# Router weights spread over the partitions by DMA and multiplied with the turned h

### What does this kernel compute?

```python
rw = _gating(hidden_states, sim_matrix, gates).reshape(b, t, E)          # E = 16
q = jnp.einsum('btc,ech,bte->bth', hidden_states, q_proj, rw)
k = jnp.einsum('btc,ech,bte->bth', hidden_states, k_proj, rw)
v = jnp.einsum('btc,ech,bte->bth', hidden_states, v_proj, rw)
scores = jnp.einsum('bqh,bkh->bqk', q, k) * scale
scores = jnp.where(causal[None], scores, -jnp.inf)
attn = jax.nn.softmax(scores, axis=-1)
ao = jnp.einsum('bqk,bkh->bqh', attn, v)
out = jnp.einsum('bth,ehc,bte->btc', ao, o_proj, rw)
```

```python
x = x + tanh(g_xattn[0]) * L0_xattn(layernorm(x), ctx, ctx)   # 16 heads
x = x + tanh(g_ffn[0]) * L0_ffn(layernorm(x))                 # 8 experts, top 2, capacity 1280
x = x + tanh(g_xattn[1]) * L1_xattn(layernorm(x), ctx, ctx)   # banded, 16 heads
x = x + tanh(g_ffn[1]) * L1_ffn(layernorm(x))                 # above
```

### What does the change do?

The products of h and the router weights are made after h has been turned. The router weights of a tile (128 tokens x 16 experts) are stored to a row of a DRAM tensor and read back into all 128 partitions, 8 KB in each; VectorE multiplies them with the turned h (hidden dimension on the partitions, tokens along the free dimension), the scale SHARE included, into `xs` in SBUF. `hres` now receives the turned h, copied by GpSimd from `hT`, which has two buffers. ScalarE and VectorE make the two f16 halves from SBUF and not from PSUM, and `turn_shares` is gone. E_LAG goes from 3 to 4, and the loops have one step more. On GpSimd the order of a step is root, residual and h, then the sum of the 16 outputs, then the norm and the fetch. The setup loads are issued by SyncE and ScalarE, and the large weights in 13 pieces between loads of the context.

```diff
 SATURATED = 16.635532
-E_LAG = 3
+E_LAG = 4
 SUM_LAG = 6
...
         expert_out = nc.dram_tensor("expert_rows", [ROWS, DM], F32, kind="Internal").ap()
+        rw_d = nc.dram_tensor("router_weights", [T, P * E1], F32, kind="Internal").ap()
...
         hn = sb("hn", [P, DM])
-        hT = sb("hT", [P, P])
+        hT = sb("hT", [P, 2, P])
...
         wo16 = sb("wo16", [P, 2, E1, DM], F16)
-        xs = part(0, E1, DM)
+        xs = part(0, E1, P)
+        rw_all = part(2, P, E1)
         xsT = sb("xsT", [P, 2, 2, E1, DM], F16)
...
                 sp.sem_inc(s, C)
-            for dst, src in LOADS:
+            sp.dma_start(xres[:, 0:4, :], x_d[:, 0:4, :]).then_inc(x_in, 16)
+            for dst, src in LOADS[0::2]:
                 sp.dma_start(dst, src).then_inc(loads, 16)
-            sp.dma_start(xres[:, 0:4, :], x_d[:, 0:4, :]).then_inc(x_in, 16)
...
             sp.dma_start(xres[:, 4:T, :], x_d[:, 4:T, :]).then_inc(x_in, 16)
-            for e3, w in enumerate((q_proj, k_proj, v_proj)):
-                sp.dma_start(wqkv[:, :, e3, :], w.rearrange("e c h -> c e h")).then_inc(w32_in, 16)
-            sp.dma_start(wo32, o_proj.rearrange("e h c -> h e c")).then_inc(w32_in, 16)
+
             h_rows_d = h_rows.rearrange("(k j p) d -> k p j d", j=2, p=P)
...
             LATE = 4
-            for k in range(LATE):
-                for j in range(2):
-                    load_ctx(None, 2 * k + 2 + j)
+            PIECES = [(wqkv[:, e:e + 4, t, :], w.rearrange("e c h -> c e h")[:, e:e + 4])
+                      for e in range(0, E1, 4) for t, w in enumerate((q_proj, k_proj, v_proj))]
+            PIECES.append((wo32, o_proj.rearrange("e h c -> h e c")))
+            for i in range(2 * LATE):
+                load_ctx(None, i + 2)
+                for dst, src in PIECES[2 * i:2 * i + 2]:
+                    sp.dma_start(dst, src).then_inc(w32_in, 16)
             with sp.Fori(LATE, T // 2 - 1) as k:
...
+            def weights_row(k, off):
+                if k is None:
+                    return rw_d[off:off + 1, :]
+                rows = rw_d.rearrange("(k j) w -> k j w", j=2)
+                return rows[bass.ds(k + off // 2, 1), off % 2, :]
+
+            def store_weights(k, off):
+
+                i = number(k, off)
+                after(sp, rw_s, i + 1)
+                sp.sem_inc(seen, 1)
+                sp.dma_start(weights_row(k, off).rearrange("o (p e) -> (o p) e", e=E1), tile(rw, k, off)).then_inc(rw_out, 16)
+
+            def spread_weights(k, off):
+
+                i = number(k, off)
+                after(sp, rw_out, i * 16 + 16)
+                sp.sem_inc(seen, 1)
+                after(sp, xs_s, i)
+                sp.sem_inc(seen, 1)
+                sp.dma_start(rw_all, weights_row(k, off).rearrange("o (p e) -> o p e", e=E1).broadcast_to([P, P, E1])).then_inc(rw_in, 16)
+
             def step(k, off):
+                if k is not None or 0 <= off - 2 < T:
+                    store_weights(k, off - 2)
                 if k is not None or 0 <= off + 3 < T:
                     load_ctx2(k, off + 3)
+                if k is not None or 0 <= off - 2 < T:
+                    spread_weights(k, off - 2)
                 if k is not None or 0 <= off - 7 < T:
...
                     pool.tensor_tensor(xt, xt, moen[:, :], ALU.add).then_inc(x2_s, 1)
+                if k is not None or 0 <= off - 1 < T:
+                    after(pool, hT_s, T + n)
+                    pool.sem_inc(taken, 1)
+                    pool.tensor_copy(tile(hres, k, off - 1), hT[:, (off - 1) % 2, :]).then_inc(h_kept, 1)
+
+            def step_late(k, off):
+                n = number(k, off)
                 if k is not None or 0 <= off < T:
-                    after(pool, h_norm, T + n + 1)
-                    pool.sem_inc(taken, 1)
-                    pool.tensor_copy(tile(hres, k, off), hn[:, :]).then_inc(h_kept, 1)
+                    after(pool, squares_s, n + 1)
+
+                    after(pool, lg_s, T + n)
+                    pool.tensor_tensor(norm[:, :], squares[:, :], powr[:, 0:1], ALU.pow).then_inc(norm_s, 1)
                 if k is not None or 0 <= off + 6 < T:
                     fetch(k, off + 6)
-                if k is not None or 0 <= off < T:
-                    after(pool, squares_s, n + 1)
-
-                    after(pool, lg_s, T + n)
-                    pool.tensor_tensor(norm[:, :], squares[:, :], powr[:, 0:1], ALU.pow).then_inc(norm_s, 1)
...
+                if k is not None or off <= T + 1:
+                    step(k, off)
                 if k is not None or 0 <= off - SUM_LAG < T:
                 if k is not None or off <= T + 1:
-                    step(k, off)
+                    step_late(k, off)
...
-                dve.wait_ge(w32_in, 64)
+                dve.wait_ge(w32_in, 208)
                 dve.tensor_reduce(widest[:, 0:1], wqkv, AX.XYZ, ALU.max, apply_absolute_value=True)
...
-            def weigh(k, off):
+            def make_shares(k, off):
                 i = number(k, off)
-                after(dve, xsT_p, i * 4)
+                after(dve, rw_in, i * 16 + 16)
                 after(dve, h_kept, T + i + 1)
-                dve.tensor_tensor(xs[:, :, :], tile(hres, k, off).unsqueeze(1).broadcast_to([P, E1, DM]),
-                                  tile(rw, k, off).unsqueeze(2).broadcast_to([P, E1, DM]), ALU.mult).then_inc(xs_s, 1)
+                after(dve, xsT_s, i * 4)
+                dve.scalar_tensor_tensor(xs, rw_all.rearrange("p t e -> p e t"), SHARE,
+                                         tile(hres, k, off).unsqueeze(1).broadcast_to([P, E1, P]), ALU.mult, ALU.mult).then_inc(xs_s, 1)
...
                 after(dve, xsT_s, i * 4 + c + 1)
-                dve.scalar_tensor_tensor(xsT[:, buffer, 1, 4 * c:4 * c + 4, :].rearrange("p e t -> p (e t)"), psS[:, c, :], SHARE,
-                                         xsT[:, buffer, 0, 4 * c:4 * c + 4, :].rearrange("p e t -> p (e t)"),
-                                         ALU.mult, ALU.subtract).then_inc(xsT_lo, 1)
+                dve.tensor_tensor(xsT[:, buffer, 1, 4 * c:4 * c + 4, :], xs[:, 4 * c:4 * c + 4, :],
+                                  xsT[:, buffer, 0, 4 * c:4 * c + 4, :], ALU.subtract).then_inc(xsT_lo, 1)
...
                 if has(1 - E_LAG):
-                    weigh(k, off - E_LAG + 1)
+                    make_shares(k, off - E_LAG + 1)
                 dve.drain()
...
                     dve.tensor_reduce(scmax[:, :], sc[:, :], AX.X, ALU.max, negate=True).then_inc(sc_m, 1)
+                if has(1 - E_LAG):
+                    for c in range(2):
+                        keep_low_shares(m + 1, (off + 1 - E_LAG) % 2, c)
                 if has(0):
...
                     after(dve, hT_p, T + n)
-                    after(dve, h_kept, T + n)
                     dve.tensor_scalar(hn[:, :], x3, mv[:, 2, 0:1], root[:, 2:3], ALU.subtract, ALU.mult).then_inc(h_norm, 1)
...
                 if has(1 - E_LAG):
-                    for c in range(4):
+                    for c in range(2, 4):
                         keep_low_shares(m + 1, (off + 1 - E_LAG) % 2, c)
...
                 if has(-1):
-                    dve.tensor_scalar(tile(rw, k, off - 1), gpr[:, :], grec[:, 0:1], None, ALU.mult)
+                    dve.tensor_scalar(tile(rw, k, off - 1), gpr[:, :], grec[:, 0:1], None, ALU.mult).then_inc(rw_s, 1)
                 if has(5):
...
                     dve.drain()
+                if has(5):
+                    dve.scalar_tensor_tensor(moe2[:, :], fetched[:, j, 1, :], gt[:, 1:2], moe[:, :], ALU.mult, ALU.add).then_inc(merged, 1)
                 if has(-1 - E_LAG):
...
                                              ALU.mult, ALU.subtract).then_inc(ao_lo, 1)
-                if has(5):
-                    dve.scalar_tensor_tensor(moe2[:, :], fetched[:, j, 1, :], gt[:, 1:2], moe[:, :], ALU.mult, ALU.add).then_inc(merged, 1)
-                dve.drain()
-
-            run_steps(dve, -5, T + 4, -5, 5, step)
+                dve.drain()
+
+            run_steps(dve, -5, T + 5, -6, 5, step)
...
         def _(act):
+            for dst, src in LOADS[1::2]:
+                act.dma_start(dst, src).then_inc(loads, 16)
             act.wait_ge(loads, 16 * len(LOADS))
...
                     after(act, lg_p, n - 3)
-                    act.copy(hT[:, :], psT[:, 3 * P:4 * P]).then_inc(hT_s, 1)
+                    act.copy(hT[:, 0, :], psT[:, 3 * P:4 * P]).then_inc(hT_s, 1)
                 if has(0):
...
-            def evacuate_shares(i, buffer, c):
-                after(act, xsT_p, i * 4 + c + 1)
+            def keep_high_shares(i, buffer, c):
+                after(act, xs_s, i + 1)
                 after(act, qkv_p, i - 1)
-                act.activation(xsT[:, buffer, 0, 4 * c:4 * c + 4, :].rearrange("p e t -> p (e t)"), psS[:, c, :], ACT.Copy,
-                               scale=SHARE).then_inc(xsT_s, 1)
```

(61 more changed lines are left out.)

### What does the profiler show before the change?

How to read it: one execution, slowest core, us unless ns; L and a number is a source line. 1 busy time by engine, 2 the same in 40 slices (tenths; PEclk the granted TensorE clock), 3 DMA queues, 4 the chain that set the end, 5 groups by cost and what they waited for, 6 DMA issues and landing times.

```text
span 2007.6 us, 53196 instructions
## 1 busy us (share of the span) xinstructions
PE 1696.0 (84%) x15277; PEld 1307.1 (65%) x15277; DVE 1422.8 (71%) x4591; ACT 1165.6 (58%) x3374; POOL 1014.8 (51%) x1504
## 2 busy tenths in 40 slices
PE   3976999980028887689999999999999999999996
PEld 2875888870017776566766777776767776677763
DVE  2787888866891112678888888888888888888762
ACT  2866888860003332346666666666676666666754
POOL 3222333330004443526667776676766677666564
PEclk9997999985558998589999999999999999999999
DMA  5000000000005463111011111011110011110000
GB/s 184 14 20 16 21 22 25 22 23 11 11 13 68 91 81 54 34 21 23 19 20 24 24 24 23 17 23 24 24 24 20 19 24 24 24 21 18 13 5 7
DMA packets 91187, 58.81 MB, mean 29 GB/s; under 512 B 16768, under 2 KB 82688, under 8 KB 91136
## 3 DMA queue, kind: packets, MB, share of 16 engines
q1 hardware_dynamic: 84480, 44.57, 7.6%
q0 software_dynamic: 6656, 13.64, 6.7%
HBM read 44.28 MB, written 13.89 MB: 29 GB/s over the span
## 4 chain that ended last, share of the span: by engine, by line
PE 52%; DVE 16%; ACT 13%; issue 7%; DVEq 4%; DMA 3%; POOL 2%; SPq 1%; ACTq 0%; POOLq 0%
PE psP L1605 13%; PE psO L1447 11%; ACT arena L1339 9%; PE psR L1439 7%; DVE xsT L1095 4%; PE psS L1567 3%; PE psS L1679 3%; PE psS L1431 2%; ACT pT L1236 2%; DVEq L1198 2%; DVE arena L937 2%; PE psR L1577 2%; DMA rows_in<-h_rows,token 2%; PE psO L1577 2%; PE psP L1500 1%
## 5 line engine op out<-in xcount | busy, mean ns | idle before, releaser
L1605 PE MATMUL psP<-w,xsT 128*128 128x384 f16 x3072 | 542.0, 327 | 2.3 <-DVE aoT L1217 1.1
L1605 PEld LDWEIGHTS psP<-w,xsT 128*128 128x128 f16 x3072 | 298.1, 98 | 187.2 <-issue 2.1
L713 POOL TENSOR_TENSOR arena<-arena 128x512 f32<-128x512 f32 x192 | 339.4, 1768 | 35.4 <-POOL arena L713 20.8
L1339 ACT ACTIVATE arena<-psS,rwz 128x128 f32<-128x128 f32 x1024 | 278.8, 402 | 70.3 <-PE psS L1679 64.3
L1447 PE MATMUL psO<-vx,pT 128*64 128x18 f32 x4096 | 241.6, 215 | 1.2 <-ACT pT L1236 1.2
L1447 PEld LDWEIGHTS psO<-vx,pT 128*64 128x64 f32 x4096 | 228.7, 141 | 5.1 <-issue 1.5
L1236 ACT COPY pT<-psR 128x512 f32<-128x512 f32 x256 | 151.8, 593 | 137.2 <-PE psR L1439 136.8
L659 POOL DMA_INDIRECT rows_in<-h_rows,token x80 | 75.7, 946 | 242.2 <-DVE token L1054 144.3
L1439 PE MATMUL psR<-ident,es 128*128 128x128 f32 x1024 | 170.8, 291 | 32.2 <-DVE aoT L1217 17.5
L777 DVE TENSOR_REDUCE mx<-psS 128x16 f32<-128x1024 f32 x128 | 156.8, 1225 | 35.0 <-issue 15.5
L1679 PE MATMUL psS<-wo,aoT 128*128 128x512 f16 x768 | 178.5, 383 | 0.9 <-DVE aoT L1217 0.9
(11 more groups left out here) (300 smaller groups left out, 3277.9 us busy)
## 6 DMA issues: line engine op xcount, KB each, us to landing
ctok<-in_ctx_dram SPq DMA_DIRECT2D x128, 64.0 KB, 1.8
vdup<-in_ctx_dram SPq DMA_DIRECT2D x128, 64.0 KB, 3.0
expert_rows<-rows_out SPq DMA_DIRECT2D x40, 128.0 KB, 1.9
h_rows<-hres SPq DMA_DIRECT2D x32, 128.0 KB, 1.8
arena<-in_L_ffn_W_dram SPq DMA_DIRECT2D x16, 256.0 KB, 4.1
out_dram<-result SPq DMA_DIRECT2D x64, 64.0 KB, 2.3
fetched<-expert_rows,fetch_row POOLq DMA_INDIRECT x128, 3.6
rows_in<-h_rows,token POOLq DMA_INDIRECT x80, 4.1
```

The lines of the kernel that those rows point to most:

```text
L713: pool.tensor_tensor(z[:, 0:4, :], z[:, 0:4, :], z[:, 4 * c:4 * c + 4, :], ALU.add).then_inc(z_half, 1)
L1339: w = act.activation(z[:, e, :], psS[:, c, (e % 4) * DM:(e % 4 + 1) * DM], ACT.Copy, scale=rwz[:, off % 2, e:e + 1])
L1605: w = pe.matmul(psP[:, 0:3 * DM], xsT[:, buffer, x_part, e, :], w16[:, w_part, e, :], start=(e == 0 and part == 0), stop=(e == E1 - 1 and ...
```

### What were the times without the change?

| what | value |
|---|---|
| median of 3 runs | 2010.67 us |
| the profiled execution: its own time | 2009.47 us |
| its span in the trace | 2007.6 us |
| TensorE busy (PE) | 1696.0 us, 84% |
| VectorE busy (DVE) | 1422.8 us, 71% |
| ScalarE busy (ACT) | 1165.6 us, 58% |
| GpSimd busy (POOL) | 1014.8 us, 51% |
| mean DMA rate over the span | 29 GB/s |

### What was expected?

TensorE was taken as the later layers' limit, with TensorE, VectorE and GpSimd coupled at 16.7 us a step after the change. Sum: 2010.7 - 72 + 10 - 6 = 1943 us, range 1905 to 1980.

### Faster or slower?

Change in run time: +9.1%.

The changed kernel takes 2189.74 us, the median of 4 runs (2187.3 to 2195.2); the kernel before took 2009.93 us beside it. The ratio is 1.0906, 95% interval 1.0875 to 1.0936: slower by 9%. The profiled execution has a span of 2188.5 us.

What follows compares the result with a forecast made beforehand.

Steps and rivals of the forecast that it cites:

- TensorE bounds the stage, and 16 transposes are worth 1.74 us a step: Later layers' stage: TensorE, busy 196.3 of 200 us, loses 16 transposes costing 1.74 us; alone it would allow about 16.1 us.
- The wait for the low half of the attention output moves behind the first turn of the probabilities: TensorE's order in a step: this wait also moves behind the first turn of the probabilities; no size of its own given.
- VectorE needs about 16.1 us, and the coupled engines settle at 16.7: Last stage's step: VectorE works 14.6 us plus 1.5 to 2 us idle; with TensorE and GpSimd it settles at 16.7 us.
- 1.2 us less over about 60 steps are 72 us: Last stage: a step falls from 17.89 to 16.7 us, 1.2 us less, over about 60 full steps 72 us.
- The strongest way to the other side: the spread takes 17 us or more: Spread's 128 reads of one 8 KB row, or short packets, make steps at least 17 + 2.7 us, kernel about 2130; slower 0.09.
- the room for it: Spread, 5.7 us plus about 2, must fit between one product of weights and h and the next: some 5 us room.
- The pipeline one step deeper costs about 10 us at the end: End of the kernel: the deeper pipeline adds one partly filled step, about 10 us.
- The setup returns about 6 us: Setup: loads in two queues, and weight pieces between the context loads, return about 6 us.

### Why was the prediction wrong?

The kernel got slower by 180 us (2189.7 against 2009.9) because VectorE's work in a step grew, and not because of the spread, which was what had been feared. The main cause is that VectorE instructions with both inputs in SBUF, and one with a single small input, wait for GpSimd's additions that are under way. The change had put GpSimd's three 1.26 us additions beside three short VectorE instructions, which then took 1.36, 1.12 and 1.11 us instead of 0.28, 0.24 and 0.39. With GpSimd's additions cut to 8 of 128 columns, and nothing else altered (the sums of the other columns are then left out), the kernel took 2022.9 us, 167 us less. The second cause is the stride of the new product: it reads the spread weights 64 bytes apart and takes 3.66 us instead of 2.28. With short additions and a packed read the kernel took 1941.6 us.

- **TensorE bounds the stage, and 16 transposes are worth 1.74 us a step.** The bound was right for the kernel before, and the work did leave. But it was worth something only as long as no other engine grew. With short additions and a packed read the step was 16.63 us instead of 17.58 before, 0.95 us less. TensorE's busy time in a step fell there from 17.26 to 15.42 us, as much as priced, but its idle time rose from 0.3 to 1.2 us, almost all of it one wait for VectorE. That run also leaves sums out, so the 0.95 us is not shown to be the change's alone.
- **The wait for the low half of the attention output moves behind the first turn of the probabilities.** It was counted as a gain without a price. The wait did move, but it became longer: TensorE idled 0.42 us there before and 3.57 us after, because VectorE, which makes that low half, came late. The first 12 products behind it took 3.70 us at a granted clock of 0.59, for the most part the lower level of 1.2 GHz, and the next 12 took 2.11 us at 0.99. With short additions and a packed read the wait was still 1.25 us a step; whether the new order or VectorE's work causes what is left was not tested.
- **VectorE needs about 16.1 us, and the coupled engines settle at 16.7.** This is the step that failed. It kept VectorE's work at its old 14.6 us: the new product was priced at the old one's 2.7 us, and the reordering on GpSimd was priced only for how long it delays the norm, not for what it runs beside. Measured, the five lines grew by 4.3 us together, and the step to 20.46 us. That 16.63 us were measured without the two costs lies near 16.7, but in a kernel that leaves sums out, and so does not confirm it.
- **1.2 us less over about 60 steps are 72 us.** The 17.89 us that the step was taken to last is one single step; the mean of 63 is 17.58. From there 16.7 us would have saved 0.9 us a step, some 55 us.
- **A row in the profile already said it.** One of GpSimd's additions of 1.27 us took 3.11 us before the change, from 1415.09 to 1418.20, beside the product of VectorE from 1414.36 to 1417.07. I averaged it into 1.77 us and counted it as GpSimd's work. It was a wait of 1.8 us, and showed that the two engines exclude one another; whoever starts second waits. The change turned who waits: after it the additions took 1.26 us each and VectorE waited.
- **The strongest way to the other side: the spread takes 17 us or more.** The direction was named and the cause was not. The 17 us had no row behind them. The spread of 1 MB landed 4.8 us after its issue (the estimate was 7.7); cut to 8 KB it left the time at 2192.8 us. By the prediction's own numbers the room for it was put too low: 16.7 less 2.7 for the product and 7.7 for the spread leaves 6.3 us and not 5.
- **The pipeline one step deeper costs about 10 us at the end.** From the last tile to the end it took 9.8 us more (82.5 against 72.7). That the size fits is in part luck: with short additions and a packed read the same stretch took 76.3 us, only 3.6 more than before, so about 6 us of the 9.8 go with the two costs.
- **The setup returns about 6 us.** The first tile of the last stage came 10.6 us earlier, and 9.4 us of them were there at the first product with `vx`, 38.8 us into the run instead of 48.2. Which part of the new setup gives them was not tested.

The costs do not add. The packed read alone gave 9 us, since VectorE then waited 1.55 us a step for TensorE instead of 0.26. TensorE's path behind the low half of the attention output was as long as VectorE's: in the changed kernel it starts with 3.57 us of idling and goes on with 12 products in 3.70 us instead of 2.11. With GpSimd's additions out of the way the same edit gave 81 us (2022.9 to 1941.6), and with them put ahead of the root 86 us (2123.5 to 2037.2). Putting the additions back to their old place alone gave 66 us of the 180: they then met the product (4.10 us) and the low halves (1.16 us each), for the low halves, which took 0.68 us with one input in PSUM, now have both inputs in SBUF. This is also why the old order could not simply be had back.

The Trainium skill has the mechanism in "SBUF — State Buffer", section "Who interferes with whom": VectorE with two SBUF inputs and a GpSimd instruction that reads SBUF take the shared ports in turn, the one that starts first holds them for its whole instruction. The rows agree: each long VectorE row ends within 0.15 us of a GpSimd addition. The same section has DMA never contending with a compute engine, and the 8 KB spread agrees, with the product at 3654 ns against 3658. For the stride, the note on 16-byte cachelines in that page's section "Door 1: The DMA port swizzle" has f32 reads free up to a step of 4 elements; the step here is 16, and the run with the packed read agrees, 2281 ns against 3658.

### What carries over to other kernels?

When work moves from a PSUM operand to an SBUF operand, or an order changes on GpSimd, list what the two engines run at the same time, not only how long each is busy: a duration that is now and then two or three times its minimum is a wait written as work, and the change may hand it to the engine that has no room. Price a new instruction by its shape and its stride, not by the one that it replaces. And when one cost is undone and little comes back, look for a second path that ended at the same moment before giving up the cause.

### What was not expected of the hardware?

- A VectorE instruction of 16 columns with a single SBUF tensor as input (the last scaling of the router weights) waited for GpSimd as well: 1118 ns beside an addition, 234 without.
- VectorE's f32 product of 2048 elements took 3.66 us with reads 64 bytes apart and 2.28 us packed: 1.38 us, or 60% more.
- GpSimd's own issue of the row fetches, which takes 0.95 to 1.05 us, took 3.57 us in the changed kernel where it met the strided product (issue from 1515.43 to 1519.00, product from 1514.45 to 1518.11). What the issue waits for was not tested.
